# Two residual graph layers on one core: selects ahead of folds in layer 0, a third penalty buffer in layer 1

## The chip, the cores and the metric

The kernel runs on one core of a Trainium2 chip. The metric is the device time of one execution, in microseconds; the time of a kernel is the median of its runs. The engines are named as in the profile: PE (matrix multiply; PEld is its weight load), DVE (vector), ACT (scalar), POOL, and SP, which here only issues DMAs. Each engine has a sequencer that reads its instructions in order; a "q" behind the engine's name (DVEq) stands for a step that the sequencer does alone, such as a wait, a register operation or a branch.

## The reference

x is 8192 x 128 in f32, adj is a symmetric 0/1 matrix of 8192 x 8192 with ones on the diagonal and about 0.8% of the others set. Two layers, each with a residual and a layer norm:

```python
# layer 0: per row, the maximum of x over the row's neighbours
vals = max over j with adj[i, j] != 0 of x[j, :]
x = layernorm(x + vals)
# layer 1: attention over the neighbours
h = x @ W
e = leaky_relu((h @ a[:128]) [:, None] + (h @ a[128:]) [None, :], 0.2)
valid = (adj > 0) & (h.sum(axis=1) != 0)[None, :]
att = where(valid, softmax(where(valid, e, -1e9)), 0)
attention = where(att >= 1e-4, att, 0) * valid.sum(axis=1)[:, None]   # 0 where the row's top <= 1e-4
x = layernorm(x + elu(h + attention @ h))
```

## The kernel before

**Layer 0** goes through 16 chunks of 512 rows (the loop over c), each through 13 groups of 5 blocks of 127 nodes: 65 steps a chunk, 1040 in all. For each block PE transposes the adjacency (L647) and ranks the set entries of every row (L656); ACT copies the ranks out as *code*. A row's k-th neighbour in a block is then picked as a 0/1 matrix, and a matmul with it (three, since x is split into three bf16 parts, L664) gathers that neighbour's features into PSUM. Each step does one pick k of the five for the five blocks of a group, two pairs and a solo: PE gathers into five PSUM banks, and DVE folds them into *best* by a maximum: *keep_pair* (L893; L890 at the first step of a chunk) for the pairs, *keep_solo* (L901). DVE also makes the picks of the coming steps (*select*, L882).

Five picks are not enough for a block in which some row has more than five neighbours. The number of further rounds comes to the engines as a word (*read_picks*), and for each step *more* is its field. If it is over zero, DVE makes the first extra pick (*select_first*, L904, into sel_x), and PE gathers it at the end of that step into a bank of its own, ps_x (*gather_first*). Further rounds, and all extra folds, come one step later. In that next step PE gathers both pairs, then runs *gather_more*, which waits for x_sel for each further round. DVE does the first pair's fold, then *keep_extras*: the extra fold (*keep_extra*, L910), then, if there are more rounds (L919), a loop (L920) of select (L921, over sel_x), gather by PE, and fold. The fold waits for x_gathered (L909) and for the pair's fold, and DVE waits for it to end (L249 is the helper *carry*, a semaphore increment that carries a wait) before it goes on. After *keep_extras* DVE counts up its register of rounds (L925), makes the next select and folds the second pair and the solo. PE's next pairs wait for these folds.

A middle stage adds, normalizes and computes h and the scores.

**Layer 1** goes through 64 row tiles of 128 rows. A tile's row of 8192 logits is cut in four pieces of 2048 (k = 0 to 3). The order on each engine is written out by hand in periods. DVE, for one period: threshold pieces 0 to 3 of the previous tile (L1116), *open_columns* (L1052; L1057 for piece 3) and *close_columns* (L1067, which subtracts the penalties and takes the maximum) for piece 3 of this tile and pieces 0, 1, 2 of the next, with the small steps of a finished tile in between. L1057 waits for *bend* on ACT (L556). ACT: *count* of a piece (L562, which also overwrites the penalties that it has read), exponentials (L569), copies of PE's transposed weights (L576). PE: transposes (*turn*, L796, which wait for the thresholds) and matmuls with h (*mix*, L804). The penalties come from HBM, 512 KB a piece, loaded by SP in order of the pieces (*load_pen*, L353): two buffers, piece k in buffer k % 2; a load waits until the count of the piece that had the buffer before is done (*counted*, which starts with a credit of 2).

Of the kernel before, what the change touches and what calls it, by code (L numbers as in the profile page):

```python
# [35 lines left out]
def resnorm_graph_kernel(nc, x, adj, W, a, out):  # L36
# [22 lines left out]
    with ctx:  # L59
# [25 lines left out]
        adj_t = sb0("adj_t", [P, 2, CHUNK], BF16)  # L85
        code = sb0("code", [P, 4, BLOCKS, CHUNK], BF16)
        sel_x = sb0("sel_x", [P, BLOCKS, CHUNK], BF16)
        best = sb0("best", [P, BLOCKS, CHUNK], F32)
        pen_o = sb0("pen_o", [P, TILES, GCOLS], BF16)
        rank_w = sb0("rank_w", [P, P], BF16)  # L90
# [36 lines left out]
        dcol = sb1("dcol", [P, N], F32)  # L127
        dlow = sb1("dlow", [P, N - PW], F32)
        wts = sb1("wts", [P, 2, N], F32)
        pen = sb1("pen", [P, 2, PW], BF16)  # L130
        wT = sb1("wT", [P, 2, WIDE], F32)
        dmax4 = sb1("dmax4", [P, 2, PIECES], F32)
        cnt4 = sb1("cnt4", [P, 2, PIECES], F32)
        sum4 = sb1("sum4", [P, 2, PIECES], F32)
        col = sb1("col", [P, 2, 12], F32)
        t_y = sb1("t_y", [P, F], F32)
        t_e = sb1("t_e", [P, F], F32)
        t_p = sb1("t_p", [P, F], F32)
        t_q = sb1("t_q", [P, F], F32)
        mean = sb1("mean", [P, 2], F32)  # L140
        var_all = sb1("var_all", [P, NT], F32)
        std_all = sb1("std_all", [P, NT], F32)
        rstd_all = sb1("rstd_all", [P, NT], F32)
        l1.close()

        ps = ctx.enter_context(nc.psum_tensor("ps", [P, 8, 512], F32))
# [64 lines left out]
        m_ddone = sem("m_ddone")  # L211
        m_dout = [sem("m_dout0"), sem("m_dout1")]
        d_in = sem("d_in")
        pen_in = [sem("pen_in0"), sem("pen_in1")]
        low_ready = sem("low_ready")
        bent_ready = sem("bent_ready")
        leaky_ready = sem("leaky_ready")
# [23 lines left out]
        HALF = RUNS // PIECES  # L241
        ring = [j % 3 for j in range(RUNS)]
        back = [2, 2] + [3] * (RUNS - 2)

        block = ctx.enter_context(nc.Block())

# [19 lines left out]
        def _(sp):  # L266
            for s, credit in ((groups_done, 1), (picks_ready, 1), (pair_kept[0], 1), (pair_kept[1], 1),
                              (solo_kept, 1), (maxima_kept, 1), (x_maxed, 1)):
                sp.sem_inc(s, credit)
            for s, credit in ((turned, 2 * RUNS), (turned_out, 2), (mixed, 2), (counted, 2), (fin_step, 1)):  # L270
                sp.sem_inc(s, credit)

            def load_adj(c, g, t):
# [73 lines left out]
                sp.wait_ge(pen_kept[t], 16 * (TOTAL + 3))  # L347

            def load_pen(t, k):
                n = PIECES * t + k  # L350
                sp.wait_ge(counted, n + 1)
                carry(sp)
                sp.dma_start(pen[:, k % 2, :], pen_dram[bass.ds(t * P, P), k * PW:(k + 1) * PW]  # L353
                             ).then_inc(pen_in[k % 2], 16)

            with sp.Fori(0, NT) as t:
                for k in range(PIECES):
# [51 lines left out]
        def _(act):  # L409
# [149 lines left out]
            def count(t, par, k):  # L559

                act.wait_ge(logit_ready, PIECES * t + k + 1)
                act.activation(pen[:, k % 2, :], wts[:, par, k * PW:(k + 1) * PW], ACT.Sign, bias=half[:, 0:1],  # L562
                               accum_out=cnt4[:, par, k:k + 1]).then_inc(counted, 1)

            def exps(t, par, k):
                w = wts[:, par, k * PW:(k + 1) * PW]
                act.wait_ge(shift_ready, t + 1)
                act.wait_ge(counted, PIECES * t + k + 3)
                act.activation(w, w, ACT.Exp, bias=col[:, par, 2:3],  # L569
                               accum_out=sum4[:, par, k:k + 1]).then_inc(exp_done, 1)  # L570

# [6 lines left out]

            def elu(t):
                act.wait_ge(fin_step, FIN * t + 3)  # L580
                act.activation(t_p[:, :], t_e[:, :], ACT.Exp).then_inc(elu_exp, 1)

            def act_period(t, par, old, cur, new):

# [51 lines left out]
        def _(pe):  # L636
# [46 lines left out]
            def gather_more(more, g, k):  # L683

                with pe.If(more > 1):
                    rounds = rounds_of(pe, more)
                    with pe.Fori(1, rounds):
                        nth = pe.snap(laters, min_val=1, max_val=MAX_SLOTS)
                        pe.wait_ge(x_sel, nth)
                        carry(pe)  # L690
                        gather(ps_x[:, :], g * BLOCKS + k, sel_x[:, k, :]).then_inc(x_gathered, 1)
                        pe.reg_add(laters, laters, 1)
                        pe.reg_add(slots, slots, 1)

# [124 lines left out]
        def _(dve):  # L819
# [94 lines left out]
            def keep_extras(more, slot, q, b):  # L914
                with dve.If(more > 0):
                    rounds = rounds_of(dve, more)
                    base = dve.snap(slots, min_val=1, max_val=MAX_SLOTS)
                    keep_extra(base, b)
                    with dve.If(rounds > 1):  # L919
                        with dve.Fori(1, rounds) as e:  # L920
                            dve.tensor_scalar(sel_x[:, q, :], code[:, slot, q, :],  # L921
                                              cap_k[:, bass.ds(e + PICKS, 1)], code_k[:, bass.ds(e + PICKS, 1)],
                                              ALU.min, ALU.is_equal).then_inc(x_sel, 1)
                            keep_extra(base + e, b)
                    dve.reg_add(slots, slots, rounds)  # L925

            select(0, 0, 1)
# [132 lines left out]
            def close_columns(t, par, k):  # L1060

                n = PIECES * t + k
                w = wts[:, par, k * PW:(k + 1) * PW]
                dve.wait_ge(leaky_ready, n + 1)
                dve.wait_ge(pen_in[k % 2], 32 * t + 16 * (k // 2) + 16)
                carry(dve)
                dve.tensor_tensor_reduce(w, w, pen[:, k % 2, :], 1.0, FLOOR,  # L1067
                                         ALU.subtract, ALU.max, dmax4[:, par, k:k + 1]).then_inc(logit_ready, 1)

            def row_max(t, par):  # L1070
# [10 lines left out]
            def row_step(t, n, par):  # L1081

                def cl(i):
                    return col[:, par, i:i + 1]

                if n == 1:
                    dve.wait_ge(exp_done, PIECES * (t + 1))
                    dve.tensor_reduce(cl(3), sum4[:, par, :], AX_X, ALU.add).then_inc(thr_step, 1)
                elif n == 2:
                    dve.wait_ge(thr_step, THR_STEPS * t + 1)  # L1090
                    dve.tensor_scalar(cl(4), cl(3), TINY, THR, ALU.max, ALU.mult).then_inc(thr_step, 1)
                elif n == 3:
                    dve.wait_ge(thr_step, THR_STEPS * t + 2)
                    dve.tensor_scalar(cl(3), cl(3), TINY, None, ALU.max).then_inc(thr_step, 1)
                elif n == 4:
                    dve.wait_ge(counted, PIECES * (t + 1) + 2)
                    dve.tensor_reduce(cl(7), cnt4[:, par, :], AX_X, ALU.add).then_inc(thr_step, 1)
                elif n == 5:
                    dve.wait_ge(thr_step, THR_STEPS * t + 3)
                    dve.reciprocal(cl(5), cl(3)).then_inc(thr_step, 1)  # L1100
                elif n == 6:
                    dve.wait_ge(thr_step, THR_STEPS * t + 4)
                    dve.tensor_scalar(cl(9), cl(7), 0.5, 0.5 * N, ALU.mult, ALU.add).then_inc(thr_step, 1)
                elif n == 7:
                    dve.wait_ge(thr_step, THR_STEPS * t + 5)
                    dve.scalar_tensor_tensor(cl(6), cl(5), THR, cl(5), ALU.is_gt, ALU.mult).then_inc(thr_step, 1)
                else:
                    dve.wait_ge(thr_step, THR_STEPS * t + 7)
                    dve.tensor_tensor(cl(8), cl(6), cl(9), ALU.mult).then_inc(thr_step, 1)
# [8 lines left out]
            def finish(t, n, par):  # L1118
# [8 lines left out]
                                             ALU.mult, ALU.add).then_inc(fin_step, 1)  # L1127
                elif n == 2:
                    dve.wait_ge(fin_step, FIN * t + 2)
                    dve.tensor_scalar(t_e[:, :], t_y[:, :], 0.0, None, ALU.min).then_inc(fin_step, 1)  # L1130
                elif n == 3:
                    dve.wait_ge(elu_exp, t + 1)
                    dve.scalar_tensor_tensor(t_q[:, :], t_y[:, :], 0.0, t_p[:, :], ALU.max, ALU.add
                                             ).then_inc(fin_step, 1)
                elif n == 4:
                    dve.wait_ge(fin_step, FIN * t + 4)
                    carry(dve)
                    dve.scalar_tensor_tensor(t_q[:, :], t_q[:, :], -1.0, x1, ALU.add, ALU.add,
                                             accum_out=mean[:, 0:1]).then_inc(fin_step, 1)
                elif n == 5:  # L1140
                    dve.wait_ge(fin_step, FIN * t + 5)
                    dve.tensor_scalar(mean[:, 1:2], mean[:, 0:1], 1.0 / F, None, ALU.mult).then_inc(fin_step, 1)
                elif n == 6:
                    dve.wait_ge(fin_step, FIN * t + 6)
                    carry(dve)
                    dve.tensor_scalar(x1, t_q[:, :], mean[:, 1:2], None, ALU.subtract).then_inc(fin_step, 1)
                else:
                    dve.wait_ge(fin_step, FIN * t + 7)
                    carry(dve)
                    dve.scalar_tensor_tensor(t_y[:, :], x1, 1.0, x1, ALU.mult, ALU.mult,  # L1150
                                             accum_out=var_all[:, bass.ds(t, 1)]).then_inc(fin_step, 1)
# [99 lines left out]
```

## Time and profile before

| | us |
|---|---|
| runs | 6888.33, 6895.63, 6898.37 |
| median | 6895.63 |
| profiled execution | 6887.9 |
| its span | 6886.2 |
| DVE busy | 6091.8 (88%) |
| PE busy | 5784.8 (84%) |
| ACT busy | 4918.2 (71%) |

The mean granted clock of PE is 0.946 of full speed. Layer 0 lies between 92 and 4640 us of the span, the middle stage between 4640 and 4850, layer 1 after that. A busy share says how long an engine worked, not whether its work set the end; that is read from the waits and the chain.

### The profile page before, as it was taken

Reading aid. Unit: us, or ns where it says so; the run is one execution under the profiler, and the core shown is the slowest. Engines: PE = TensorE matmul, PEld = TensorE weight load, DVE = VectorE, ACT = ScalarE, POOL = GpSimd, SP = SyncE. Lnnn points to the kernel's source line nnn. Section 1 sums busy time; section 2 is a strip of 40 time slices with the busy share of each in tenths; the row PEclk is TensorE's granted clock in tenths of the full one; section 3 lists DMA queues with packets and bytes.
Section 4 is the critical chain, followed back from the end, with each engine's and each line's share of the span. In section 5 each row is a group of like instructions: output and inputs, shape, how many; then the busy total and the mean of one; then the engine's idle time right before and its main releaser. Section 6 shows DMA issues by size and latency. Waiting matters only on the chain.

```text
span 6886.2 us, 124404 instructions
## 1 busy us (share of the span) xinstructions
PE 5784.8 (84%) x34108; PEld 3478.1 (51%) x34583; DVE 6091.8 (88%) x7121; ACT 4918.2 (71%) x7980; POOL 5.8 (0%) x34
## 2 busy tenths in 40 slices
PE   4999989988989999998999989886477777777777
PEld 2444434444444444444444444443477777777776
DVE  7998988888889988998989889884799999999997
ACT  6776757666767766776767667662588888888886
POOL 0000000000000000000000000000000000000000
PEclk9999999999999999999999999997788888898888
DMA  3333323333333333333333333330222222222222
GB/s 102 101 93 91 94 79 90 90 91 87 93 87 93 96 87 92 100 94 90 95 93 94 92 84 96 90 89 24 82 72 65 69 70 65 72 66 68 70 66 65
DMA packets 311457, 574.55 MB, mean 83 GB/s; under 512 B 35346, under 2 KB 169190, under 8 KB 310518
## 3 DMA queue, kind: packets, MB, share of 16 engines
q1 hardware_dynamic: 301988, 561.01, 29.3%
q8 instruction: 325, 5.32, 0.3%
q10 hardware_dynamic: 8658, 4.23, 0.3%
q14 instruction: 486, 3.98, 0.2%
HBM read 422.60 MB, written 141.43 MB: 82 GB/s over the span
## 4 chain that ended last, share of the span: by engine, by line
PE 60%; DVE 20%; issue 11%; ACT 5%; DVEq 3%; DMA 0%; ACTq 0%; SPq 0%; another core or an unknown queue 0%
PE ps L664 39%; PE ps L804 9%; DVE best L893 8%; PE ps L796 6%; DVE best L910 3%; PE ps L647 3%; PE ps L656 3%; DVE wts L1116 2%; DVE wts L1057 2%; ACT wts L556 2%; ACT wT L576 2%; DVEq L919 1%; ACT pen L562 1%; DVE best L901 1%; DVE sel_all L882 0%
## 5 line engine op out<-in xcount | busy, mean ns | idle before, releaser
L664 PE MATMUL ps<-sel_all,parts 128*128 128x512 bf16 x15136 | 3707.4, 383 | 220.4 <-DVE best L893 180.9
L893 DVE TENSOR_TENSOR best<-best,ps 128x1024 f32<-128x1024 f32 x2048 | 2483.9, 1218 | 175.6 <-PE ps L664 130.4
L664 PEld LDWEIGHTS ps<-sel_all,parts 128*128 128x128 bf16 x15600 | 1466.4, 99 | 1889.2 <-DVE best L893 341.6
L437 ACT ACTIVATE code<-ps 128x512 bf16<-128x512 f32 x1050 | 624.1, 594 | 1242.8 <-PE ps L656 1114.1
L804 PE MATMUL ps<-hid,wT 128*128 128x128 f32 x8192 | 1045.6, 285 | 43.4 <-ACT wT L576 43.4
L804 PEld LDWEIGHTS ps<-hid,wT 128*128 128x128 f32 x8192 | 1007.7, 201 | 55.2 <-ACT wT L576 55.2
L796 PE MATMUL ps<-identf,wts 128*128 128x128 f32 x4096 | 583.6, 293 | 464.6 <-DVE wts L1116 464.6
L882 DVE TENSOR_SCALAR sel_all<-code,cap_k 128x2560 bf16<-128x2560 bf16 x833 | 735.3, 883 | 142.4 <-DVE best L910 100.4
L796 PEld LDWEIGHTS ps<-identf,wts 128*128 128x128 f32 x4096 | 502.3, 151 | 491.1 <-DVE wts L1116 367.6
L438 ACT ACTIVATE sel_all<-ps,edge 128x512 bf16<-128x512 f32 x1050 | 714.2, 680 | 0.0
L432 ACT ACTIVATE adj_t<-ps 128x512 bf16<-128x512 bf16 x1050 | 615.0, 586 | 120.8 <-PE ps L647 120.0
L901 DVE TENSOR_TENSOR best<-best,ps 128x512 f32<-128x512 f32 x1024 | 699.5, 683 | 0.0
L425 ACT ACTIVATE pen_o<-adj_i,big 128x635 bf16<-128x635 int32 x844 | 693.3, 822 | 0.0
L576 ACT ACTIVATE wT<-ps 128x1024 f32<-128x1024 f32 x512 | 517.3, 1023 | 233.8 <-PE ps L804 210.3
L1067 DVE CUSTOM_DVE_ANT_0 wts<-wts,pen 128x2048 f32<-128x2048 f32 x256 | 586.3, 2290 | 86.5 <-DMA pen<-pen_scratch 74.6
L562 ACT ACTIVATE pen<-wts,half 128x2048 bf16<-128x2048 f32 x256 | 514.1, 2008 | 144.8 <-DVE dmax L1067 144.8
L420 ACT ACTIVATE adj_b<-adj_i 128x635 bf16<-128x635 int32 x844 | 615.5, 729 | 0.0
L1116 DVE SCALAR_TENSOR_TENSOR wts<-wts,col 128x2048 f32<-128x2048 f32 x256 | 600.9, 2347 | 2.3
L569 ACT ACTIVATE wts<-wts,col 128x2048 f32<-128x2048 f32 x256 | 511.6, 1998 | 0.0
L647 PEld LDWEIGHTS ps<-ident,adj_b 128*128 128x128 bf16 x4200 | 324.5, 99 | 366.9 <-issue 104.1
L647 PE MATMUL ps<-ident,adj_b 128*128 128x128 bf16 x4200 | 413.4, 222 | 106.3 <-issue 71.9
L1052 DVE SCALAR_TENSOR_TENSOR wts<-dcol,s_all,dlow 128x2048 f32<-128x2048 f32 x192 | 450.5, 2346 | 0.2 <-DVE dlow L1041 0.2
(134 smaller groups left out, 2814.2 us busy)
## 6 DMA issues: line engine op xcount, KB each, us to landing
adj_i<-in_adj SPq DMA_DIRECT2D x848, 317.5 KB, 3.4
pen_scratch<-pen_o SPq DMA_DIRECT2D x844, 158.8 KB, 3.4
pen<-pen_scratch SPq DMA_DIRECT2D x256, 512.0 KB, 3.8
m_x<-in_x SPq DMA_DIRECT2D x16, 256.0 KB, 2.8
dcol<-d_scratch SPq DMA_DIRECT2D x1, 4096.0 KB, 11.9
out_x<-x_all SPq DMA_DIRECT2D x4, 1024.0 KB, 7.5
x_all<-in_x ACTq DMA_DIRECT2D x13, 280.0 KB, 4.2
counts<-code SPq DMA_DIRECT2D x209, 5.0 KB
```

The source lines that it names most:

```text
L425: act.activation(pen_o[:, t, :], adj_i[:, t, :], ACT.Relu, bias=big[:, 0:1], scale=-BIG).then_inc(pen_made, 1)
L437: act.activation(code[:, three_apart[g], q, :], ps_c[:, :], ACT.Copy).then_inc(code_ready, 1)
L438: act.activation(first[:, three_apart[g], q, :], ps_c[:, :], ACT.Relu, bias=edge[:, 0:1]).then_inc(first_ready, 1)
L576: act.activation(wT[:, j % 2, :], ps[:, 2 * ring[j]:2 * ring[j] + 2, :].rearrange("p a b -> p (a b)"), ACT.Copy).then_inc(turned_out, 1)
L647: last = pe.transpose(ps_t[:, h + t * P:h + (t + 1) * P], adj_b[:, two_apart[g], t, q, :], ident[:, :])
L664: last = pe.matmul(dst, parts[:, part, blk, :], picked, start=(part == 0), stop=(part == 2))
L796: last = pe.transpose(ps[:, 2 * ring[j] + i // 4, (i % 4) * P:(i % 4 + 1) * P], wts[:, par, b * P:(b + 1) * P], identf[:, :])
L804: last = pe.matmul(po[par], wT[:, j % 2, i * P:(i + 1) * P], hid[:, b, :], start=(b == 0), stop=(b == NT - 1))
L882: dve.tensor_scalar(sel[:, k - 1, :, :], code[:, three_apart[g], :, :], cap_k[:, k:k + 1], 128.0 - k, ALU.min, ALU.is_equal).then_inc(sel_ ...
L893: dve.tensor_tensor(acc, acc, got, ALU.max).then_inc(pair_kept[p], 1)
L901: dve.tensor_tensor(best[:, 4, :], best[:, 4, :], ps_g[:, 4, :], ALU.max).then_inc(solo_kept, 1)
L1116: dve.scalar_tensor_tensor(w, w, col[:, par, 4:5], w, ALU.is_ge, ALU.mult).then_inc(thr_done, 1)
```

## The change

In layer 0, *keep_extras* on DVE makes the select of a further round ahead of the preceding fold instead of behind it, into a buffer of its own, sel_y. The loop over the further rounds, and the branch around it, stand ahead of the last fold. DVE waits for the preceding gather before it overwrites sel_y, and PE waits for the preceding fold (x_maxed) before it gathers again into ps_x.

In layer 1 there are three buffers for the penalties. Piece 0 has buffer 0, piece 2 buffer 2, and pieces 1 and 3 share buffer 1; each load waits for the count of the piece that had its buffer last, with the credit of *counted* at 4. To make room, four small buffers of layer 1 are laid over others that are no longer needed.

```diff
+        sel_y = sb0("sel_y", [P, CHUNK], BF16)
...
-        pen = sb1("pen", [P, 2, PW], BF16)
+        pen = sb1("pen", [P, 3, PW], BF16)
...
-        t_e = sb1("t_e", [P, F], F32)
+        t_e = W_sb[:, :]
...
-        t_q = sb1("t_q", [P, F], F32)
+        t_q = x_all[:, NBLK - 1, :]
...
-        std_all = sb1("std_all", [P, NT], F32)
-        rstd_all = sb1("rstd_all", [P, NT], F32)
+        std_all = s_all
+        rstd_all = var_all
...
+        pen_of = [0, 1, 2, 1]
+        counts_in = [1, 4, 3, 6]
+        COUNT_CREDIT = 4
...
             def load_pen(t, k):
-                n = PIECES * t + k
-                sp.wait_ge(counted, n + 1)
+                sp.wait_ge(counted, PIECES * t + counts_in[k])
                 carry(sp)
-                sp.dma_start(pen[:, k % 2, :], pen_dram[bass.ds(t * P, P), k * PW:(k + 1) * PW]
-                             ).then_inc(pen_in[k % 2], 16)
+                sp.dma_start(pen[:, pen_of[k], :], pen_dram[bass.ds(t * P, P), k * PW:(k + 1) * PW]
+                             ).then_inc(pen_in[pen_of[k]], 16)
...
                     with pe.Fori(1, rounds):
                         nth = pe.snap(laters, min_val=1, max_val=MAX_SLOTS)
+                        kept = pe.snap(slots, min_val=1, max_val=MAX_SLOTS)
                         pe.wait_ge(x_sel, nth)
+                        pe.wait_ge(x_maxed, kept)
                         carry(pe)
-                        gather(ps_x[:, :], g * BLOCKS + k, sel_x[:, k, :]).then_inc(x_gathered, 1)
+                        gather(ps_x[:, :], g * BLOCKS + k, sel_y[:, :]).then_inc(x_gathered, 1)
...
                     base = dve.snap(slots, min_val=1, max_val=MAX_SLOTS)
-                    keep_extra(base, b)
                     with dve.If(rounds > 1):
                         with dve.Fori(1, rounds) as e:
-                            dve.tensor_scalar(sel_x[:, q, :], code[:, slot, q, :],
+                            dve.wait_ge(x_gathered, base + e - 1)
+                            carry(dve)
+                            dve.tensor_scalar(sel_y[:, :], code[:, slot, q, :],
                                               cap_k[:, bass.ds(e + PICKS, 1)], code_k[:, bass.ds(e + PICKS, 1)],
                                               ALU.min, ALU.is_equal).then_inc(x_sel, 1)
-                            keep_extra(base + e, b)
+                            keep_extra(base + e - 1, b)
+                    keep_extra(base + rounds - 1, b)
                     dve.reg_add(slots, slots, rounds)
```

The waits of *count*, *exps*, *close_columns* and the row steps follow the new buffers and the new credit.

## Rows read from the trace of the kernel before

**Rows 1.** Both layers: stretch, length; busy PE, PEld, DVE, ACT, POOL; clock, DMA share, GB/s.

```profile
92.00:4640.00 4548.00, 4128.34 (x21240) 1926.56 (x21713) 4039.80 (x4629) 3153.43 (x6017) 0.00 (x0) 0.98 0.34 91
4850.00:6886.00 2036.00, 1511.21 (x12288) 1472.83 (x12288) 1896.21 (x2247) 1642.39 (x1667) 0.00 (x0) 0.88 0.23 69
```

**Rows 2.** Who waited for whom in layer 0 (92 to 4640): us, times, longest us.

```profile
PE ps L664 <- DVE best L893: 180.1, 193, 1.7
...
PE ps L664 <- DVE sel_x L921: 129.7, 67, 2.4
...
DVE sel_all L882 <- DVE best L910: 100.4, 147, 1.0
...
DVE best L890 <- issue: 50.8, 14, 3.9
DVE sel_x L921 <- DVE best L910: 42.7, 67, 0.7
```

**Rows 3.** The chain of waits around one single extra fold: start us, us, what.

```profile
111.55 0.70 DVE best L910
...
112.38 0.17 DVEq L919
...
112.81 0.05 DVEq L925
...
112.91 0.06 DVE sel_all L882
```

**Rows 4.** The chain of waits around a second round; then the select that follows it.

```profile
103.92 0.70 DVE best L910
...
105.28 0.42 DVE sel_x L921
...
105.84 0.82 PE ps L664 x3
...
107.77 0.06 DVE sel_all L882
```

**Rows 5.** Sequencer steps by line (q: sequencer): count, ns min/median/max, first and last start.

```profile
L920 DVEq MOVE  x49: 44/44/44, 105.0 to 4635.8; - x49
...
L909 DVEq ALU_OP  x254: 40/40/45, 102.9 to 4632.8; - x127
```

**Rows 6.** Who waited for whom in layer 1 (4850 to 6886).

```profile
DVE wts L1067 <- DMA pen<-pen_scratch: 74.6, 63, 3.5
```

**Rows 7.** DMA issues on the page: count, KB each, median us from issue to landing.

```profile
pen_scratch<-pen_o SPq DMA_DIRECT2D x844, 158.8 KB, 3.4
pen<-pen_scratch SPq DMA_DIRECT2D x256, 512.0 KB, 3.8
```

**Rows 8.** The timeline of one row tile: start us, us, engine, line, operation; idle before, releaser.

```profile
5622.34 1.97 PE L796 MATMUL ps<-identf,wts 128*128 128x128 f32 x8 [5.66 <-DVE wts L1116]
...
5626.89 1.03 ACT L576 ACTIVATE wT<-ps 128x1024 f32<-128x1024 f32 x1 [3.13 <-PE ps L804]
...
5636.22 0.33 SPq L353 DMA_DIRECT2D pen<-pen_scratch  x1
...
5640.12 2.29 DVE L1067 CUSTOM_DVE_ANT_0 wts<-wts,pen 128x2048 f32<-128x2048 f32 x1 [1.03 <-DMA pen<-pen_scratch]
...
5641.91 0.33 SPq L353 DMA_DIRECT2D pen<-pen_scratch  x1
...
5642.47 2.02 ACT L556 ACTIVATE wts<-dcol,s_all 128x2048 f32<-128x2048 f32 x1
...
5645.20 2.29 DVE L1057 SCALAR_TENSOR_TENSOR wts<-dcol,wts 128x2048 f32<-128x2048 f32 x1
...
5650.57 2.34 DVE L1116 SCALAR_TENSOR_TENSOR wts<-wts,col 128x2048 f32<-128x2048 f32 x1
```

**Rows 9.** The timeline where L1057 waited for bend (L556), first tile.

```profile
4878.42 1.99 ACT L556 ACTIVATE wts<-dcol,s_all 128x2048 f32<-128x2048 f32 x1
...
4880.56 2.29 DVE L1057 SCALAR_TENSOR_TENSOR wts<-dcol,wts 128x2048 f32<-128x2048 f32 x1 [4.17 <-ACT wts L556]
```

More of the change, by code:

```diff
@@ L213, in resnorm_graph_kernel @@
         d_in = sem("d_in")
-        pen_in = [sem("pen_in0"), sem("pen_in1")]
+        pen_in = [sem("pen_in0"), sem("pen_in1"), sem("pen_in2")]
         low_ready = sem("low_ready")
@@ L269, in _ @@
                 sp.sem_inc(s, credit)
-            for s, credit in ((turned, 2 * RUNS), (turned_out, 2), (mixed, 2), (counted, 2), (fin_step, 1)):
+            for s, credit in ((turned, 2 * RUNS), (turned_out, 2), (mixed, 2), (counted, COUNT_CREDIT), (fin_step, 1)):
                 sp.sem_inc(s, credit)
@@ L561, in count @@
                 act.wait_ge(logit_ready, PIECES * t + k + 1)
-                act.activation(pen[:, k % 2, :], wts[:, par, k * PW:(k + 1) * PW], ACT.Sign, bias=half[:, 0:1],
+                act.activation(pen[:, pen_of[k], :], wts[:, par, k * PW:(k + 1) * PW], ACT.Sign, bias=half[:, 0:1],
                                accum_out=cnt4[:, par, k:k + 1]).then_inc(counted, 1)
@@ L567, in exps @@
                 act.wait_ge(shift_ready, t + 1)
-                act.wait_ge(counted, PIECES * t + k + 3)
+                act.wait_ge(counted, PIECES * t + k + 1 + COUNT_CREDIT)
                 act.activation(w, w, ACT.Exp, bias=col[:, par, 2:3],
@@ L580, in elu @@
                 act.wait_ge(fin_step, FIN * t + 3)
-                act.activation(t_p[:, :], t_e[:, :], ACT.Exp).then_inc(elu_exp, 1)
+                act.activation(t_p[:, :], t_e, ACT.Exp).then_inc(elu_exp, 1)
             def act_period(t, par, old, cur, new):
@@ L1064, in close_columns @@
                 dve.wait_ge(leaky_ready, n + 1)
-                dve.wait_ge(pen_in[k % 2], 32 * t + 16 * (k // 2) + 16)
+                dve.wait_ge(pen_in[pen_of[k]], (32 * t + 16 * (k // 2) if pen_of[k] == 1 else 16 * t) + 16)
                 carry(dve)
-                dve.tensor_tensor_reduce(w, w, pen[:, k % 2, :], 1.0, FLOOR,
+                dve.tensor_tensor_reduce(w, w, pen[:, pen_of[k], :], 1.0, FLOOR,
                                          ALU.subtract, ALU.max, dmax4[:, par, k:k + 1]).then_inc(logit_ready, 1)
@@ L1095, in row_step @@
                 elif n == 4:
-                    dve.wait_ge(counted, PIECES * (t + 1) + 2)
+                    dve.wait_ge(counted, PIECES * (t + 1) + COUNT_CREDIT)
                     dve.tensor_reduce(cl(7), cnt4[:, par, :], AX_X, ALU.add).then_inc(thr_step, 1)
@@ L1129, in finish @@
                     dve.wait_ge(fin_step, FIN * t + 2)
-                    dve.tensor_scalar(t_e[:, :], t_y[:, :], 0.0, None, ALU.min).then_inc(fin_step, 1)
+                    dve.tensor_scalar(t_e, t_y[:, :], 0.0, None, ALU.min).then_inc(fin_step, 1)
                 elif n == 3:
                     dve.wait_ge(elu_exp, t + 1)
-                    dve.scalar_tensor_tensor(t_q[:, :], t_y[:, :], 0.0, t_p[:, :], ALU.max, ALU.add
+                    dve.scalar_tensor_tensor(t_q, t_y[:, :], 0.0, t_p[:, :], ALU.max, ALU.add
                                              ).then_inc(fin_step, 1)
@@ L1137, in finish @@
                     carry(dve)
-                    dve.scalar_tensor_tensor(t_q[:, :], t_q[:, :], -1.0, x1, ALU.add, ALU.add,
+                    dve.scalar_tensor_tensor(t_q, t_q, -1.0, x1, ALU.add, ALU.add,
                                              accum_out=mean[:, 0:1]).then_inc(fin_step, 1)
@@ L1145, in finish @@
                     carry(dve)
-                    dve.tensor_scalar(x1, t_q[:, :], mean[:, 1:2], None, ALU.subtract).then_inc(fin_step, 1)
+                    dve.tensor_scalar(x1, t_q, mean[:, 1:2], None, ALU.subtract).then_inc(fin_step, 1)
                 else:
```

## The prediction

> **What bounds the kernel now.** I read in this order: the table by stage, then who waited for whom in each of the two long stages, then the chain of waits around one extra round, then the timeline of one row tile of layer 1.
>
> The stages first [rows 1]. Layer 0 lasts 4548 us, with PE busy 4128 and DVE 4040 of it; layer 1 lasts 2036, with DVE busy 1896, PE 1511, ACT 1642. So layer 0 alternates between PE and DVE, and layer 1 is DVE's. The span is 6886.2 us and the profiled execution took 6887.9; the median of the three runs, 6895.6, lies 7.7 above. I make the sum against 6887.9 and add the 7.7 at the end.
>
> In layer 0 the waits [rows 2] show where the two engines stall each other. PE waits 129.7 us, in 67 pieces of 1.94, for the select at L921: these are the extra rounds after the first. It waits another 180.1 us in 193 pieces, 0.93 each, for the pair fold at L893. By the timeline of all 1040 steps, nearly all of that (169 us) comes right after a step with exactly one extra round, of which there are 205. DVE itself stands idle right after an extra fold: 100.4 us in 147 pieces ahead of the next select of the main rounds (0.68 each), and 42.7 us in 67 pieces ahead of the L921 select (0.64 each). The chain of waits shows what that idle time is [rows 3]. The extra fold starts at 111.55 and ends near 112.25, but the next select starts only at 112.91. In between DVE's sequencer wakes on the fold, then at 112.38 works out the number of rounds and branches on it (L919, *rounds > 1*), and only at 112.81 reaches L925. So 0.43 us of every such gap is register arithmetic and a branch that could have been done earlier.
>
> In layer 1 one wait stands out: 74.6 us in 63 pieces ahead of L1067, on the load of the penalties [rows 6]. The timeline [rows 8] shows which piece: k = 2. Its load is issued at 5636.22, lands 3.8 us later [rows 7], and DVE starts at 5640.12 after 1.03 us idle. In the steady tiles the pieces 0, 1 and 3 have no such wait: 63 waits stand against 64 tiles.
>
> **The change, part by part. Layer 0, one extra round only.** The single-round path loses no instruction that touches data. But *If(rounds > 1)* moves ahead of the fold, and with it L919's arithmetic (0.17 us at 112.38 [rows 3]) and the jump. What hides it is the pair fold before it, 1.22 us long. DVE's sequencer runs ahead of its engine: the first time, it does the last register step before the extra fold (L909) at 102.9 [rows 5], while the pair fold runs, and the extra fold starts at 103.92 [rows 4]. So the cover is 1.0 us (by the timeline it is never less where the fold stands behind a pair fold), and 0.43 goes under it; without the cover it would cost the same 0.43 as now, so nothing is lost. What remains behind the fold is the wake-up and L925, so the gap falls from 0.67 to 0.24. Upper bound: 205 x 0.43 = 88 us. But PE can only gain where it waits for that DVE chain. Going through the 205 steps and taking the smaller of 0.43 to 0.47 and PE's wait behind that fold, 140 give the whole, 37 a part and 28 nothing: **77 us**. Ends: 60 (the 140 alone) and 88.
>
> **Layer 0, second and further rounds.** Now: fold at 103.92, select at 105.28, gather on PE at 105.84 until 106.66, then the second fold, and the next select of the main rounds at 107.77 [rows 4]. Between the end of fold one (104.62) and the select there is 0.66 us of loop set-up; then the select takes 0.41, PE starts 0.14 later, its three matmuls take 0.82. The select is not removed, and PE still has to wait for the first fold, since both gathers write the same PSUM bank (the new wait on x_maxed). So select plus fold are as long as before, in the other order. What disappears is the 0.66: the loop set-up runs under the pair fold, with 0.75 us to hide (0.64, and about 0.1 for the added wait on x_gathered) under a cover of 1.0. There are 49 loops [rows 5]: 49 x 0.66 = **32 us**. The 67 - 49 = 18 later rounds gain less, because their select now stands behind the gather that it waits for and ahead of its fold; of the 0.58 us that a loop-back costs there now ((42.7 - 49 x 0.66) / 18), I take 0.45 as saved: **8 us**. After the last fold the loop's counting and branch are gone too, 0.17 of the 0.4 ahead of 107.77 (the second fold ends near 107.38), in 49 places; PE waits behind half of them, now longer than that: **5 us**. PE's own addition, one wait and one register copy in 67 rounds, runs while PE is idle for this very release: 0, at most 67 x 0.1 = 7. A queue to name: behind DVE's new wait on x_gathered stand the select and the fold, and PE's next pairs wait for both; but PE issues that gather before the pair that the preceding fold waited for, so it has always been met. Ends for these rounds together: 28 (0.2 us per round comes back as issue) and 55.
>
> **Layer 1.** Load k = 2 used to wait for the count of piece 0 of its own tile; now it waits for nothing beyond load k = 1, right behind which it is issued. So the 74.6 us vanish there. What is late next? In DVE's order after L1067 (k = 2) come the row steps, one threshold and L1057, which needs ACT's bend (L556). In [rows 8] bend runs from 5642.47 to 5644.49 and L1057 starts at 5645.20: 0.71 us of slack, 0.70 to 0.98 in nearly all tiles. A release from bend to L1057 takes 0.15 us where it is the last to come (4880.41 to 4880.56 [rows 9]). Bend does not move with the load: ACT has worked without a pause since 5626.89, when PE released it, and PE started at 5622.34 on DVE's threshold of the same period [rows 8]. This loop (threshold, PE's first turn and mix, ACT's copies, exponentials and counts, bend, L1057, threshold) takes 22.15 from PE's start to the end of bend, 0.15 to L1057, and 7.71 from there to the end of the next threshold (5652.91 [rows 8]): 30.0 to 30.1 us, while a tile now takes 30.7 (by the same timeline). So of 1.03 us only about 0.60 is gained per tile: 62 x 0.60 = 37, and some 5 for the first tiles, whose wait is up to 3.5 us: **42 us**. The rest should show as DVE waiting for L556. Ends: 31 (0.5 a tile) and 74.6 (bend doesn't hold).
>
> SP's queue: load k = 0 of the next tile moves right behind load k = 3 of this one, and 2 behind 1. Load 3 was issued at 5641.91 and lands 3.8 later; its fold can't start before L1057 ends at 5647.49 [rows 8]: 1.8 us of slack, 1.2 after the gain. In layer 0 each load of adjacency has a store right behind it in the same queue, and the store still lands 3.4 us after its issue [rows 7], so I price the neighbour at nothing. Nothing else is queued on SP there.
>
> The four shared buffers (t_e, t_q, std_all, rstd_all) change no instruction: nothing.
>
> Sum: 77 + 32 + 8 + 5 + 42 = 164. 6887.9 - 164 + 7.7 = **6731 us**, 2.4% less. By the ends, 119 to 218 are gained: 6678 to 6777.
>
> **The rivals.** *Every wait that is touched vanishes whole* (bend is ready sooner, PE always gains): 88 + 55 + 74.6 = 218, 6678 us. For it: the chain of waits runs through the gap behind all 205 single folds. Against: 28 of them have no PE wait behind them, and bend's place in ACT's unbroken run. 0.10.
>
> *The branch isn't hidden*: if DVE's sequencer doesn't get past it before the engine is free, the singles give nothing, and neither do the tails: 32 + 8 + 42 = 82, 6814 us. Against: the cover of 1.0 us against 0.43. 0.10.
>
> *Layer 1 doesn't do what it says*: load 0 right behind load 3 shares the engines with it and piece 3 waits in place of piece 2. From 1.2 us of delay on it costs; to eat the whole 0.6 it must be 1.8, half of a 3.8 us landing. Then 122 are left: 6774 us. 0.05.
>
> *Slower*: the jump over the loop. It is taken in 205 steps. DVE pays 3.6 us where the chunk loop jumps back to its top (50.8 us in 14 pieces [rows 2]); if the moved jump cost that, 2.6 us each would stick out of the 1.0 us cover. From 164 / 2.6 = 63 such places the change loses; with all 205 it would stand 6731 + 533 = 7264 us. Against: the same jump is taken 205 times now, and the gap around it averages 0.68, longest 1.0 [rows 2]. The Trainium skill (Runtime: NRT & Kernel Launch, Instruction fetch mechanics) says that a taken branch to a target outside the two loaded pages of instructions has to fetch the page before anything runs; by that rule a site could land across a page border after any change of the code's length. The trace has such a stall at the loop's top and none around L919. 0.03.
>
> **How the numbers follow.** Forecast 0.69, the rivals 0.10, 0.10, 0.05 and 0.03, and 0.03 that little moves. Faster by over 0.2%, which is about what a measurement of this kernel can tell from no change: 0.69 + 0.10 + 0.10 + 0.05 = 0.94; same 0.03; slower 0.03. The range takes the ends of the forecast, which reach the first and third rivals, with a few us for code that shifts at the chunk loop's top: 6675 to 6788. The hidden-branch rival, the slower one and the case of no change lie outside, 0.16.
>
> **What would show it.** L919 ahead of the extra fold in the chain, and the idle time behind single folds at 0.2 to 0.3 us; the select of a second round ahead of the first fold, with PE's 1.94 us wait cut to about 1.3 and put down to the fold; layer 1 with no wait for the penalties at L1067 and about 0.4 to 0.5 us per tile for L556 at L1057, a tile at 30.1. Wrong if the gap behind the folds stays at 0.68, if L1057 shows no wait, or if L1067 waits again at piece 3.

## The result and the profile after

| | before | changed |
|---|---|---|
| median of the runs | 6891.98 us (4 runs) | 6735.24 us (4 runs) |
| ratio, 95% interval | | 0.9777 (0.9764 to 0.9789) |
| profiled execution | 6887.9 | 6733.9 |
| its span | 6886.2 | 6732.2 |
| layer 0, to the first instruction of the middle stage | 4654.8 | 4504.8 |
| middle stage | 203.6 | 203.5 |
| layer 1 | 2027.8 | 2023.8 |

The forecast was 6731. But the two layers did not share the gain as forecast: layer 0 gave 150 us where 122 were expected, layer 1 gave 4 where 42 were expected. The line numbers of the changed kernel are higher: the extra fold is L915 (it was L910), the pair fold L898 (L893), the select of the main rounds L887 (L882), the select of a further round L927 (L921), the arithmetic on the rounds L922 and the branch behind it L923 (both L919); in layer 1 the subtraction of the penalties is L1074 (L1067), the opening of piece 3 L1064 (L1057), the threshold L1123 (L1116), bend L559 (L556), the transposes L801 (L796), the matmuls with h L809 (L804).

Who waited for whom in layer 0 of the changed kernel (us, times, longest us):

```profile
PE ps L667 <- DVE best L898: 99.4, 143, 1.1
PE ps L667 <- DVE best L915: 76.3, 67, 1.5
DVE best L895 <- issue: 65.9, 14, 5.2
...
DVE sel_all L887 <- DVE best L915: 42.9, 151, 0.6
```

Beside [rows 2]: the idle time behind an extra fold fell from 0.68 us to 42.9 / 151 = 0.28. PE's wait in a further round is now put down to the fold and fell from 1.94 to 76.3 / 67 = 1.14. The wait for the pair fold fell from 180.1 to 99.4. One line rose: the first fold of a chunk waits 4.7 us behind the jump to the loop's top where it waited 3.6.

The chain of waits around the same single extra fold as in [rows 3] (start us, us, what):

```profile
109.51 0.21 DVEq L922
109.72 1.23 DVE best L898
...
110.97 0.70 DVE best L915
...
111.79 0.05 DVEq L932
...
111.90 0.06 DVE sel_all L887
```

The round arithmetic (L922) is done before the pair fold even starts. Behind the extra fold, which ends at 111.67, only the wake-up and L932 (L925 before) are left: 0.23 us to the select.

And around the second round of [rows 4]:

```profile
103.18 0.24 DVEq L922
...
103.46 0.04 DVEq L923
...
104.23 0.41 DVE sel_y L927
104.63 0.61 DVE best L915
...
105.33 0.82 PE ps L667 x3
...
106.27 0.70 DVE best L915
...
107.19 0.06 DVE sel_all L887
```

The branch, L923, runs at 103.46, under the pair fold, which started at 103.09 and takes 1.22 us. The select stands ahead of the first fold, PE starts 0.09 us behind that fold, and from the start of the first extra operation to the next main select it takes 2.96 us where it took 3.85.

Adding up the lengths of the steps in both timelines (1039, each from one fold of the second pair to the next), by the number of extra rounds in a step:

| extra rounds | steps | before, us each | changed | difference, all |
|---|---|---|---|---|
| 0 | 785 | 3.77 | 3.77 | +4.3 |
| 1 | 205 | 5.58 | 5.15 | -89.2 |
| 2 | 36 | 8.01 | 6.91 | -39.7 |
| 3 | 10 | 11.07 | 9.44 | -16.3 |
| 4 and 6 | 3 | 16.9 | 13.7 | -9.6 |

The 15 chunk tops together are 15 us longer; 12 of them, with +13, are in the first row.

In layer 1 one line of the waits of the changed kernel tells most:

```profile
DVE wts L1064 <- ACT wts L559: 62.3, 63, 4.2
```

The 74.6 us for the penalties [rows 6] are gone, and DVE now waits nearly as long for bend. In the timeline of one tile of the changed kernel, beside [rows 8]:

```profile
5621.13 1.97 PE L801 MATMUL ps<-identf,wts 128*128 128x128 f32 x8 [5.95 <-DVE wts L1123]
5622.89 3.41 PE L809 MATMUL ps<-hid,wT 128*128 128x128 f32 x16
...
5626.34 1.03 ACT L579 ACTIVATE wT<-ps 128x1024 f32<-128x1024 f32 x1 [3.79 <-PE ps L809]
...
5638.02 2.29 DVE L1074 CUSTOM_DVE_ANT_0 wts<-wts,pen 128x2048 f32<-128x2048 f32 x1
...
5641.92 2.02 ACT L559 ACTIVATE wts<-dcol,s_all 128x2048 f32<-128x2048 f32 x1
...
5644.09 2.29 DVE L1064 SCALAR_TENSOR_TENSOR wts<-dcol,wts 128x2048 f32<-128x2048 f32 x1 [0.92 <-ACT wts L559]
...
5651.86 1.97 PE L801 MATMUL ps<-identf,wts 128*128 128x128 f32 x8 [5.96 <-DVE wts L1123]
```

L1074 for piece 2 starts without a wait. But bend ends 22.81 us after PE's start at 5621.13; it was 22.15. The difference arises in PE's first block and mix: the mix took 3.41 us, and it took 2.75 before. PE starts on the threshold once every 30.73 us, as before.

### The profile page after: what moved, and what is told of

The parts are those of the page before. It is cut to its first block, busy times and chain, and to the rows that moved or that the text cites. A ratio compares the mean times of both kernels' runs of the same rounds, so it can differ in the third digit from the quotient of the medians.

```text
span 6732.2 us, 124150 instructions
## 1 busy us (share of the span) xinstructions
PE 5782.1 (86%) x34108; PEld 3508.1 (52%) x34583; DVE 6092.4 (90%) x7121; ACT 4911.3 (73%) x7980; POOL 5.8 (0%) x34
## 4 chain that ended last, share of the span: by engine, by line
PE 64%; DVE 16%; issue 12%; ACT 5%; DVEq 2%; ACTq 0%; DMA 0%; SPq 0%; another core or an unknown queue 0%
PE ps L667 42%; PE ps L809 10%; DVE best L898 6%; PE ps L801 6%; PE ps L650 3%; PE ps L659 3%; DVE best L915 3%; DVE wts L1123 2%; ACT wts L559 2%; ACT wT L579 2%; ACT pen L565 1%; DVEq L258 0%; DVE sel_all L887 0%; DVEq L964 0%; DVE best L906 0%
## 5 line engine op out<-in xcount | busy, mean ns | idle before, releaser
L898 DVE TENSOR_TENSOR best<-best,ps 128x1024 f32<-128x1024 f32 x2048 | 2481.2, 1217 | 147.7 <-PE ps L667 123.4
L809 PE MATMUL ps<-hid,wT 128*128 128x128 f32 x8192 | 1086.7, 292 | 43.6 <-ACT wT L579 43.6
L809 PEld LDWEIGHTS ps<-hid,wT 128*128 128x128 f32 x8192 | 1048.7, 208 | 55.4 <-ACT wT L579 55.4
L801 PE MATMUL ps<-identf,wts 128*128 128x128 f32 x4096 | 580.8, 292 | 432.8 <-DVE wts L1123 432.8
L887 DVE TENSOR_SCALAR sel_all<-code,cap_k 128x2560 bf16<-128x2560 bf16 x833 | 734.7, 882 | 59.6 <-DVE best L915 42.9
L801 PEld LDWEIGHTS ps<-identf,wts 128*128 128x128 f32 x4096 | 506.0, 152 | 447.9 <-DVE wts L1123 388.4
L1123 DVE SCALAR_TENSOR_TENSOR wts<-wts,col 128x2048 f32<-128x2048 f32 x256 | 600.7, 2346 | 2.3
L1074 DVE CUSTOM_DVE_ANT_0 wts<-wts,pen 128x2048 f32<-128x2048 f32 x256 | 586.1, 2290 | 10.8 <-DVE wts L1059 1.5
```

Source lines behind the costliest of these rows:

```text
L801: last = pe.transpose(ps[:, 2 * ring[j] + i // 4, (i % 4) * P:(i % 4 + 1) * P], wts[:, par, b * P:(b + 1) * P], identf[:, :])
L809: last = pe.matmul(po[par], wT[:, j % 2, i * P:(i + 1) * P], hid[:, b, :], start=(b == 0), stop=(b == NT - 1))
L887: dve.tensor_scalar(sel[:, k - 1, :, :], code[:, three_apart[g], :, :], cap_k[:, k:k + 1], 128.0 - k, ALU.min, ALU.is_equal).then_inc(sel_ ...
L898: dve.tensor_tensor(acc, acc, got, ALU.max).then_inc(pair_kept[p], 1)
L1123: dve.scalar_tensor_tensor(w, w, col[:, par, 4:5], w, ALU.is_ge, ALU.mult).then_inc(thr_done, 1)
```

## Experiments on layer 1

The theory after this look: the mix is longer because PE's clock is at half its rate for a longer time. The granted clock says so. Two stretches of the kernel before, from PE's start at 5622.34 on, and two of the changed kernel, from 5621.13 on (columns as in [rows 1]: the clock is the number behind POOL's 0.00):

```profile
5622.30:5625.70 3.40, 3.36 (x16) 3.36 (x17) 3.40 (x4) 1.46 (x2) 0.00 (x0) 0.50 0.50 154
5625.90:5629.00 3.10, 3.10 (x30) 3.10 (x29) 3.10 (x2) 2.11 (x2) 0.00 (x0) 1.00 0.00 0
```

```profile
5621.10:5625.90 4.80, 4.77 (x23) 4.77 (x24) 4.80 (x4) 1.46 (x2) 0.00 (x0) 0.50 0.68 218
5626.10:5629.00 2.90, 2.90 (x28) 2.90 (x28) 2.90 (x3) 2.66 (x2) 0.00 (x0) 1.00 0.00 0
```

The clock falls to 0.50, which is 1.2 GHz, while PE stands idle ahead of the third block, and it comes back to 1.00, 2.4 GHz, 3.5 us after PE's start in the kernel before, 4.8 us after it in the changed one. This time at 0.50 behind PE's start is called the slow stretch below. So an earlier start bought PE a longer slow stretch. The rival is the loop of the prediction with other lengths: PE's slow stretch is what it is, and any time taken from DVE's part of the loop is gained.

**The layer-1 part alone.** The kernel before, with pen of three buffers, *pen_of*, *counts_in* and *COUNT_CREDIT* as in the change, and *keep_extras* and *gather_more* as before.

```diff
-        pen = sb1("pen", [P, 2, PW], BF16)
+        pen = sb1("pen", [P, 3, PW], BF16)
...
-                sp.wait_ge(counted, n + 1)
+                sp.wait_ge(counted, PIECES * t + counts_in[k])
```

> The kernel before with the layer-1 part of the change alone (three penalty buffers). Clock theory: PE starts sooner after DVE's threshold, but its clock stays at half speed until the same moment, so bend comes no sooner, a tile stays at 30.72 us, and the kernel gains some 4 us in the first tiles: about 6888, no change to be measured. The step as predicted: 0.60 us per tile, about 42 us in all, 6850.

Measured: 6886.92 us, ratio to the kernel before 0.9994 (0.9984 to 1.0003): no change. PE's starts on the threshold:

```profile
5610.70 1.97 PE L798 MATMUL ps<-identf,wts 128*128 128x128 f32 x8 [5.96 <-DVE wts L1118]
5641.42 1.97 PE L798 MATMUL ps<-identf,wts 128*128 128x128 f32 x8 [5.95 <-DVE wts L1118]
```

30.72 us a tile. The third buffer takes the wait away and gains nothing by itself.

**DVE's part of the loop made longer.** In the changed kernel one small step of a finished tile stands ahead of the second threshold in place of behind it.

```diff
+                if out_of:
+                    finish(t - 2, 1, par)
                 if old:
                     threshold(t - 1, prev, 1)
-                if out_of:
-                    finish(t - 2, 1, par)
```

> The changed kernel with one small step of a finished tile (0.27 us of DVE) moved from behind the second threshold to ahead of it, into the part of the loop from L1057 (L1064 in the changed kernel) to that threshold; DVE does no more work in all. Clock theory: PE starts 0.27 us later, its clock rises at the same moment, and a tile stays at 30.72: 6735. Rival (a loop of fixed lengths, PE's slow stretch included): 30.99 per tile, 62 x 0.27 = 17 us more, 6752.

Measured: 6737.29 us, 0.9775 (0.9759 to 0.9791). The step cost more there than I had reckoned: from the start of L1064 to the end of the threshold it takes 8.32 us in place of 7.71, 0.6 more, so the rival's price would have been 37 us. Two PE starts, and the slow stretch behind one:

```profile
5625.81 1.97 PE L801 MATMUL ps<-identf,wts 128*128 128x128 f32 x8 [6.55 <-DVE wts L1123]
5656.55 1.97 PE L801 MATMUL ps<-identf,wts 128*128 128x128 f32 x8 [6.58 <-DVE wts L1123]
```

```profile
5625.80:5629.30 3.50, 3.49 (x17) 3.49 (x18) 3.50 (x3) 0.83 (x2) 0.00 (x0) 0.50 0.88 281
5629.50:5632.00 2.50, 2.50 (x25) 2.50 (x25) 2.50 (x2) 1.58 (x2) 0.00 (x0) 1.00 0.02 7
```

The tile stays at 30.7 us. PE starts 0.6 us later in the loop, and the clock comes back 3.5 us after its start instead of 4.8: the longer DVE part is paid back whole by a shorter slow stretch.

**DVE's part of the loop made shorter.** Four row steps of a finished tile, which stood behind L1064, go ahead of it, into DVE's wait for bend.

```diff
+                if old:
+                    for n in range(3, 7):
+                        row_step(t - 1, n, prev)
                 if cur:
                     open_columns(t, par, 3)
-                if old:
-                    for n in range(3, 7):
-                        row_step(t - 1, n, prev)
```

> The changed kernel with four small row steps (0.5 us of DVE) moved from behind L1057 (L1064) to ahead of it, where DVE stands idle for bend 0.92 us per tile. Clock theory: PE starts 0.5 us sooner, stays at half speed 0.5 us longer, and a tile stays at 30.72: 6735. Rival (a loop of fixed lengths): 30.2 per tile, 62 x 0.5 = 31 us less, 6704.

Measured: 6733.95 us, 0.9769 (0.9753 to 0.9786). The part got 0.2 us shorter, not 0.5 (7.51 for 7.71): L1074 now stands idle for 0.28 us behind L1064, with nothing between them to fill the release. So the rival's price would have been 12 us.

```profile
5622.24 1.97 PE L801 MATMUL ps<-identf,wts 128*128 128x128 f32 x8 [5.75 <-DVE wts L1123]
5652.96 1.97 PE L801 MATMUL ps<-identf,wts 128*128 128x128 f32 x8 [5.76 <-DVE wts L1123]
```

```profile
5622.20:5627.40 5.20, 5.16 (x24) 5.16 (x25) 5.20 (x5) 1.46 (x2) 0.00 (x0) 0.50 0.63 202
```

Again 30.72, and a slow stretch of over 5.2 us. The two theories lie only 12 us apart here; the measured 1 us less than the changed kernel fits the clock, and the trace shows it: the tile did not follow DVE's part down.

One thing more can be read from these traces. The whole time at 0.50 in a tile, from its fall in PE's pause on, in the kernel before, the changed one, the longer and the shorter DVE part:

```profile
5619.10:5625.70 6.60, 3.36 (x16) 3.36 (x17) 6.60 (x11) 4.08 (x4) 0.00 (x0) 0.50 0.27 82
5619.20:5625.90 6.70, 4.77 (x23) 4.77 (x24) 6.70 (x5) 3.35 (x4) 0.00 (x0) 0.50 0.49 157
5622.60:5629.30 6.70, 3.49 (x17) 3.49 (x18) 6.45 (x8) 4.03 (x4) 0.00 (x0) 0.50 0.46 147
5620.70:5627.40 6.70, 5.16 (x24) 5.16 (x25) 6.70 (x6) 2.96 (x4) 0.00 (x0) 0.50 0.49 157
```

Behind each of these the clock is at 1.00 for at least 23.4 us of the 30.7, so the whole time at 0.50 is between 6.6 and 7.3 us in all four. What differs is how much of PE's work falls into it: 3.36, 4.77, 3.49 and 5.16 us.

**PE kept busy in its pause.** 48 transposes of the identity ahead of the third block of a tile, into the PSUM bank that this block overwrites; the wait for that bank is moved ahead of them.

```diff
+                pe.wait_ge(turned_out, RUNS * t + j - back[j] + 3)
+                if j == 2:
+                    for i in range(48):
+                        pe.transpose(ps[:, 2 * ring[j], (i % 4) * P:(i % 4 + 1) * P], identf[:, :], identf[:, :])
                 pe.wait_ge(thr_done, PIECES * t + j // HALF + 1)
-                pe.wait_ge(turned_out, RUNS * t + j - back[j] + 3)
```

> The changed kernel, with 48 transposes of the identity put into PE's pause of 5.96 us ahead of the third transpose block of a tile; they go to the PSUM bank that this block overwrites next. Clock theory: PE no longer falls to half speed there, the first block and mix take about 3 us in place of 5.23, bend is ready 2 us sooner, DVE never waits for it, and a tile falls to DVE's own 29.7 us: 62 x 1.0 = 63 us gained on the changed kernel, 6672. Rival (bend is late because ACT's own run is long, whatever PE's clock): 6735, no change against the changed kernel.

Measured: 6668.05 us, ratio to the kernel before 0.9674 (0.9658 to 0.9691), 67 us less than the changed kernel, and the fastest of all that ran. PE's timeline (the 48 are L800, the block L804, the mix L812), and the clock behind its start:

```profile
5613.78 5.40 PE L800 MATMUL ps<-identf 128*128 128x128 f32 x48
5619.59 1.09 PE L804 MATMUL ps<-identf,wts 128*128 128x128 f32 x8 [0.41 <-DVE wts L1126]
5620.52 1.95 PE L812 MATMUL ps<-hid,wT 128*128 128x128 f32 x16
...
5649.19 1.09 PE L804 MATMUL ps<-identf,wts 128*128 128x128 f32 x8 [0.41 <-DVE wts L1126]
```

```profile
5619.50:5623.00 3.50, 3.41 (x31) 3.41 (x32) 3.50 (x5) 2.01 (x3) 0.00 (x0) 1.00 0.68 206
```

The clock no longer falls in a tile: from 4790 to 6640 us it averages 1.00, in the changed kernel 0.89. The block takes 1.09 us for 1.97, the mix behind it 1.95 for 3.41. In the waits of layer 1 DVE stands idle for bend twice, 6.0 us in all, at its start, and a tile takes 29.6 us, which is DVE's own work (1896 us busy in layer 1, for 64 tiles). More work on PE made the kernel faster.

**The same with two penalty buffers.** The layer-0 part of the change, two buffers, and the 48 transposes.

> The layer-0 part of the change with two penalty buffers, and the 48 transposes of the identity in PE's pause. Clock theory: with PE at full speed ACT gets to the count of piece 0 about 1.6 us sooner, so the load of piece 2 lands 0.5 us before DVE needs it even with two buffers: the same as with three, about 6669. Rival (the third buffer is what frees DVE): the wait of 1 us per tile at L1067 remains, 6735.

Measured: 6677.28 us, 0.9691 (0.9675 to 0.9708): 9 us more than with three buffers (layer 1 takes 1966.4 us by the traces, 1957.5 with three), 60 less than without the transposes. Of the waits for the penalties these are left:

```profile
DVE wts L1075 <- DMA pen<-pen_scratch: 5.1, 2, 3.6
```

So the wait that the third buffer was to remove was itself a child of the slow stretch: ACT counted piece 0 late because PE's first mix was late. In the tile that begins at 5625.79 in this run the count starts at 5635.61, 9.82 us after PE's start; in the tile of [rows 8] it starts at 5633.79, 11.45 us after it. The third buffer is worth 9 us, and only once the clock stays up. (These 5.1 us lie in the first tiles; the rest is some 0.06 us a tile of idle time ahead of the same subtraction.)

**Half the filling.** 24 transposes in place of 48.

> The changed kernel with 24 transposes of the identity in PE's pause in place of 48; some 4.8 us of it stay idle. If the clock still falls in what is left, the block and mix behind it are slow for a part of the stretch: between 6668 and 6735. If half the filling is enough: 6668.

Measured: 6688.23 us, 0.9709 (0.9693 to 0.9725). By the timeline a tile takes 29.9 us on the mean and the clock averages 0.73 in the 5 us behind the threshold: it still falls in most tiles, for a shorter time. The 24 take 2.78 us, where the expectation left them 1.2 of the pause, and 3.3 us of it stay idle. 47 of the 67 us are there.

## Experiments on layer 0

**The layer-0 part alone.** *keep_extras*, *gather_more* and sel_y as changed, layer 1 as before.

```diff
+        sel_y = sb0("sel_y", [P, CHUNK], BF16)
...
         pen = sb1("pen", [P, 2, PW], BF16)
```

> The kernel before with the layer-0 part of the change alone (selects ahead of folds, sel_y; two penalty buffers in layer 1). If the two parts add up as the two traces say (150 us in layer 0, 4 in layer 1): 6739. If layer 0 gave only the 122 us of the prediction and layer 1 the rest: 6770.

Measured: 6737.36 us, 0.9782 (0.9765 to 0.9798). The parts add up: layer 0 carries the change, 2 us short of all of it.

**Fold first, select behind it, inside the loop.** The branch, the set-up of the loop and the last fold outside it stay as changed.

```diff
                         with dve.Fori(1, rounds) as e:
-                            dve.wait_ge(x_gathered, base + e - 1)
-                            carry(dve)
+                            keep_extra(base + e - 1, b)
                             dve.tensor_scalar(sel_y[:, :], code[:, slot, q, :],
...
-                            keep_extra(base + e - 1, b)
                     keep_extra(base + rounds - 1, b)
```

> The changed kernel, but inside the loop over further rounds each fold stands ahead of the next select again; the branch, the loop's set-up and the own buffer stay as changed. Theory (most of the gain is set-up and branch taken from behind the fold; the order itself saves the wake-up, about 0.4 us in each of 49 first further rounds, and nothing in the 18 later ones): 6755. If the order carries the whole 65 us that steps with two and more rounds gained: 6800. If the order carries nothing: 6735.

Measured: 6754.19 us, 0.9800 (0.9784 to 0.9816), and layer 0 is 20 us longer than in the changed kernel. The time is what was expected, but by two parts that I had not: by the steps, those with two and more rounds are 33 us longer (0.54 for the first further round, 0.37 for a third), and the 15 chunk tops together 16 us shorter. The chain of waits at the second round shown above:

```profile
104.44 0.70 DVE best L915
...
105.41 0.42 DVE sel_y L926
105.83 0.14 issue
105.96 0.82 PE ps L667 x3
...
106.90 0.70 DVE best L915
```

Fold, 0.27 of wake-up and issue, select, 0.14, PE: from the first fold's start to PE's, 1.52 us; with the select first, 104.23 to 105.33, 1.10. Of the 66 us that the steps with several rounds gained, the order thus carries about half, the set-up taken out from behind the folds the other half; and the singles, which have no select to move, kept all of their gain (93 us here).

## Why the prediction was right, and where it was not

The time and the sign came out as forecast, 6735 for 6731. But the sum holds one term that failed, and others that were too small by nearly as much.

*The branch under the pair fold* was right: L922 runs ahead of the fold and L923 under it; neither the unhidden branch nor a stall at the moved jump shows. The gap behind an extra fold is 0.28 where 0.24 was said. The term was put at 77 and measured 89, all that 205 x 0.43 could give. What failed is the cap by PE's wait in the same step: the 28 steps in which PE did not wait there still got shorter by 0.33 us on the mean, and the 32 with a short wait by 0.43. A DVE that is ahead by 0.4 us seems to keep that lead until the next place at which PE waits: the steps without extra rounds gave nothing of it back.

*Second and further rounds* were put at 32 + 8 + 5 = 45 and measured 66. The 0.66 behind the first fold are gone as said, but not all of them were set-up: with the fold first again, 0.27 of wake-up and issue still stand there, which leaves 0.39. And the argument that select and fold take the same time in either order left out what lies between them. Behind the fold, the select costs a wake-up, and PE a release of 0.14; ahead of it, the select starts as the pair fold ends, the fold joins it without a gap, and PE's release takes 0.09. In the steps with two rounds 0.84 us is saved up to the second fold's start, not 0.66. Behind the last fold 0.21 is saved on the mean (0.17, as I had it, at the median), and it counts in all these places, not in half of them. (49 x 0.17 / 2 is 4, not the 5 of the sum.) A later round gains 0.53, where 0.45 was said.

*Not in the sum* were the chunk tops, +15 us. The fold there waits for nothing that the profile shows, 3.6 us before and 4.7 after, and 3.6 again with the fold first in the loop. The forecast had allowed a few us for this. The Trainium skill (Runtime: NRT & Kernel Launch, Instruction fetch mechanics) has the cost of a taken branch depend on whether its target is in the pages of instructions at hand; that fits a price that moves with the code, but no run here looks at it, and it stays open.

*Layer 1* is the step that failed. The prediction named the right next wait, bend, and the right loop, PE's first block and mix included; it then said that bend "does not move with the load", with 22.15 us from PE's start to its end as a fixed length. That length holds 3.5 us of PE at half its clock, and the row that shows it (0.88 as the layer's mean clock, [rows 1]) was not asked about. In the changed kernel the slow stretch is 4.8 us, DVE waits for bend 0.99 us a tile (62.3 / 63) where 0.4 to 0.5 was said, and a tile takes 30.72 us as before. In the kernel before, the changed one, the layer-1 part alone and those with DVE's part 0.6 us longer or 0.2 shorter, PE starts once in 30.7 us, and what DVE gains or loses is made up by the slow stretch, that is by how much of PE's first block and mix falls into the time at half clock; with PE kept busy the stretch and the 30.7 are gone together. That is shown. What sets the moment at which the clock comes back is not: it does not follow PE's start by a fixed time (3.5, 4.8 and over 5.2 us), and beyond the filling of PE's pause no run here varied anything else that could set it.

*Load 0 right behind load 3* cost nothing, as said: the median landing rose from 3.8 to 4.3 us, and there is no wait for the penalties at L1074.

The range (6675 to 6788) held, but by luck in part: 28 us too little in one layer stood against 38 too much in the other. The parts alone, 6737 and 6887, show what the sum did not.

## What to carry to other kernels

Take whatever doesn't depend on an operation's result, register arithmetic and branches included, out from behind the wait for it: under the operation ahead it was free, and 0.43 us in 205 places was the largest term here. Before time taken out of a loop through PE is counted as gained, look at the granted clock behind PE's pause; if the clock falls there, the loop may give the time back by doing more of PE's work at the low clock, and idle work for PE in the pause can be worth more than the wait that one set out to remove. And measure the parts of a change by themselves: a total that fits can hide two errors of opposite sign.

## What the hardware showed that I had not expected

A pause of 5.6 to 6.6 us on PE was followed by 3.5 to over 5.2 us at half its clock. In the changed kernel and its two variants with another DVE part that was 5.2, 4.8 and 3.5 us behind pauses of 5.8, 6.0 and 6.6: the later PE started, the shorter, while the whole time at half clock stayed between 6.6 and 7.3 us a tile. So five kernels with different DVE loops kept one tile time, 30.7 us. The Trainium skill (TensorE: Matmul & The Clock Gate, Part 1) has the throttled state as the default, which activity releases; the run with 48 idle transposes agrees: its clock averages 0.98 over layer 1 where the changed kernel has 0.88, and layer 1 is 66 us shorter. With 24 transposes 47 us were gained.
